# Eight items of other rows behind the own ones, and row tiles split further ahead in more places

## The edit

Eight items of other rows now lie behind the own ones, and eight ahead, not 4 and 12. The tile slots of the items are numbered anew for it. Loads of row tiles go into 6 slots, the two new ones in the place of the raw Wv. GpSimd makes the high part, the scaled tile and the low part of row tiles 0 to 3, one after the other, and the high parts of tiles 4 to 7, all before the first scaling of the probabilities; it then scales five batches, not three, before the next tile. VectorE makes low parts from tile 4 on. Tiles 0 to 18 have 11 places for their parts (8 of them in the region, two of the old ones and the third old one), and are split eight tiles ahead of the sums; from tile 22 on it is three places and three ahead, as before. The diff, cut to its core:

```diff
 FAR = -3.0e38
-LAST_OTHERS = 4
+LAST_OTHERS = 8
...
     PIECED = 3
-    FEEDS, EARLY = 4, 4
+    FEEDS, RAW, EARLY = 4, 6, 4
     RESB, BEHIND = 5, 2
...
     MASKS_AHEAD = 4
-    READY = 3
+    READY, AHEAD, SPREAD = 3, 8, 22
     EARLY_ITEMS = 24
...
                       for f in range(EARLY)]
+        early_parts = [split[:, 2 * x0 + s * 4 * C:2 * x0 + (s + 1) * 4 * C].rearrange("p (a t c) -> p a t c", a=2, t=2)
+                       for s in (*range(EARLY, 2 * EARLY), *range(EARLY))]
         p_row = region[:, p0:].rearrange("p (h v) -> p h v", h=OWN)
...
         x_tile = [(region[:, (s - SLOTS) * TILE:(s - SLOTS + 1) * TILE] if s >= SLOTS else
...
         wv_raw = resb[:, 0:KC]
+        raw_tile = [feed[:, s] for s in range(FEEDS)] + [resb[:, 2 * s:2 * s + 2] for s in range(RAW - FEEDS)]
         wv_high = sb("wv_high", [P, KC, C], F16)
...
         early_in = [sem(f"early_in{f}") for f in range(EARLY)]
-        feed_in = [sem(f"feed_in{s}") for s in range(FEEDS)]
+        feed_in = [sem(f"feed_in{s}") for s in range(RAW)]
         out_stored = [sem(f"out_stored{s}") for s in range(RESB)]
...
+        def item_slot(i):
+            return SLOTS + i if i < FIRST_SLOTS else (i - FIRST_SLOTS) % SLOTS
+
         def stat_slot(p):
-            return (p - (ITEMS - CACHED)) % CACHED
-
-        def item_slot(i):
-            return i if i < CACHED else (i - CACHED) % SLOTS
+            return item_slot((p - (ITEMS - CACHED)) % CACHED)
...
-            return i - CACHED if i < CACHED + SLOTS else i - SLOTS
-
+            return i - SLOTS
...
-            again = 0 if i < CACHED else (i - CACHED) // SLOTS + 1
+            again = max(i - FIRST_SLOTS, 0) // SLOTS
             eng.wait_ge(x_in[item_slot(i)], 16 * (stat_uses(item_slot(i)) + again))
...
+        def raw_slot(f):
+
+            return (f - EARLY) % RAW if f < ROW_PAIRS else (f - ROW_PAIRS) % FEEDS
+
         def tile_at(f):
-            return early_tile[f] if f < EARLY else feed[:, (f - EARLY) % FEEDS]
+            return early_tile[f] if f < EARLY else raw_tile[raw_slot(f)]
         def tile_in(f):
-            return early_in[f] if f < EARLY else feed_in[(f - EARLY) % FEEDS]
+            return early_in[f] if f < EARLY else feed_in[raw_slot(f)]
         def wait_tile(eng, f):
-            eng.wait_ge(tile_in(f), 16 if f < EARLY else 16 * ((f - EARLY) // FEEDS + 1))
+            eng.wait_ge(tile_in(f), 16 * sum(raw_slot(f2) == raw_slot(f) for f2 in range(EARLY, f + 1)) if f >= EARLY else 16)
+
+        def wait_split(eng, f):
+
+            if f < EARLY:
+                eng.wait_ge(x_early, f + 1)
+            else:
+                eng.wait_ge(x_ready, f - EARLY + 1)
+
...
         def pool_makes_both(f):
-            return f < READY or f < ROW_PAIRS and f % 3 == 0 or f >= ROW_PAIRS
+            return f < AHEAD or f < ROW_PAIRS and f % 3 == 0 or f >= ROW_PAIRS
...
+        PLACES = 2 * EARLY + 3
+
         def place_of(f):
+
+            if f < 2 * EARLY:
+                return early_parts[f]
+            if PLACES <= f < SPREAD - 3:
+                return early_parts[f - PLACES]
             return places[(f - ROW_PAIRS) % 3]
+
+        def room_ahead(t):
+
+            if t + AHEAD < SPREAD:
+                return [t + AHEAD]
+            return [t + READY] if SPREAD <= t + READY < ROW_PAIRS else []
...
-            if f < ROW_PAIRS:
-                if f >= 3:
-                    eng.wait_ge(y_done, 2 * (f - 3) + t + 1)
-            else:
+            if f >= ROW_PAIRS:
                 eng.wait_ge(y_done, sums_before(f - 2))
+            elif f >= SPREAD:
+                eng.wait_ge(y_done, 2 * (f - 3) + t + 1)
+            elif f >= PLACES:
+                first = f - PLACES if f < SPREAD - 3 else 2 * EARLY + (f - ROW_PAIRS) % 3
+                eng.wait_ge(y_done, 2 * first + 2)
+            elif f >= EARLY and f < 2 * EARLY:
+                eng.wait_ge(x_early, f - EARLY + 1)
...
                 tile_load(f)
-
-            for f in range(EARLY + FEEDS, ROW_PAIRS + FEEDS):
-                sp.wait_ge(x_ready, f - FEEDS + 1)
+            sp.wait_ge(wv_ready, KC)
+            for f in range(EARLY + FEEDS, EARLY + RAW):
+                tile_load(f)
+
+            for f in range(EARLY + RAW, ROW_PAIRS):
+                wait_split(sp, f - RAW)
+                tile_load(f)
+            for f in range(ROW_PAIRS, ROW_PAIRS + FEEDS):
+                wait_split(sp, f - FEEDS)
                 tile_load(f)
...
                 if f < TILES:
-                    sp.wait_ge(x_ready, f - FEEDS + 1)
+                    wait_split(sp, f - FEEDS)
...
             pool.wait_ge(q_turned, OWN_ITEMS)
-            for f in range(READY):
-                high(f)
-
             wide_mean = neg_mean.unsqueeze(2).broadcast_to([P, KC, P])
...
-            LEAD = 3
-            for b in range(LEAD):
+            for f in range(EARLY):
+                high(f)
+                pool.wait_ge(x_high_pool, f + 1)
+                nc.gpsimd.tensor_scalar(tile_at(f), tile_at(f), alpha, 1.0, ALU.mult, ALU.mult).then_inc(x_scaled, 1)
+                pool.wait_ge(x_scaled, f + 1)
+                nc.gpsimd.tensor_tensor(x_low(f), tile_at(f), x_high(f), ALU.subtract).then_inc(x_early, 1)
+            for f in range(EARLY, AHEAD):
+                high(f)
+
+            LEAD, FIRST_BATCHES = 3, 5
+            for b in range(FIRST_BATCHES):
                 scale(b)
-            for f in range(READY, ROW_PAIRS):
-                if (f - READY) % 2 == 0:
-                    scale((f - READY) // 2 + LEAD)
+            for f in range(AHEAD, ROW_PAIRS):
+                if f % 2 == 0:
+                    scale((f - AHEAD) // 2 + FIRST_BATCHES)
                 high(f)
...
                 high(f)
-            for b in range((ROW_PAIRS - READY + 1) // 2 + LEAD, ROW_BANKS + LEAD):
+            for b in range((ROW_PAIRS - AHEAD) // 2 + FIRST_BATCHES, ROW_BANKS + LEAD):
                 scale(b)
...
                 pe.wait_ge(p_ready, b + 1)
-                pe.wait_ge(x_ready, h // 2 + 1)
+                wait_split(pe, h // 2)
                 if h >= ROW_SUM_BANKS:
...
                 pe.wait_ge(p_ready, b + 1)
-                pe.wait_ge(x_ready, f + 1)
+                wait_split(pe, f)
                 pe.wait_ge(y_seeded, n + 1)
...
             high_probs(0)
+            act.wait_ge(q_turned, OWN_ITEMS)
             for f in range(ROW_PAIRS):
...
                     high_probs(f // 2 + 1)
-                if f + READY < ROW_PAIRS and not pool_makes_both(f + READY):
-                    high_row(f + READY)
+                for g in room_ahead(f):
+                    if not pool_makes_both(g):
+                        high_row(g)
                 keep_rows(f)
...
             part(nc.vector.tensor_tensor(shift2[:, OWN:2 * OWN], neg_m, other_top, ALU.subtract))
-            split_rows(0)
+            split_rows(EARLY)
             dve.wait_ge(join_act, 1)
...
             low_probs(0)
-            for f in range(1, READY):
+            for f in range(EARLY + 1, AHEAD):
                 split_rows(f)
...
                     low_probs(f // 2 + 1)
-                if f + READY < ROW_PAIRS:
-                    split_rows(f + READY)
+                for g in room_ahead(f):
+                    split_rows(g)
...
                 dve.wait_ge(wv_done, n + 1)
...
```

More of the change, by code:

```diff
@@ L93, in criss_cross_program @@
         assert (SLOTS - HEAD_SLOTS) * TILE <= PAIRS * H
-        assert FIRST_SLOTS * TILE <= T_Q and FIRST_OWN % 2 == 0 and LAST_OTHERS % 2 == 0
+        assert FIRST_SLOTS * TILE <= T_Q and FIRST_OWN % 2 == 0 and LAST_OTHERS % 2 == 0 and FIRST_OWN >= FIRST_SLOTS
         x_tile = [(region[:, (s - SLOTS) * TILE:(s - SLOTS + 1) * TILE] if s >= SLOTS else
@@ L219, in criss_cross_program @@
         x_high_pool = sem("x_high_pool")
+        x_early = sem("x_early")
+        x_scaled = sem("x_scaled")
         x_ready = sem("x_ready")
@@ L232, in criss_cross_program @@
         LATE = 2 * 16
+        def item_slot(i):
+            return SLOTS + i if i < FIRST_SLOTS else (i - FIRST_SLOTS) % SLOTS
         def stat_slot(p):
-            return (p - (ITEMS - CACHED)) % CACHED
-        def item_slot(i):
-            return i if i < CACHED else (i - CACHED) % SLOTS
+            return item_slot((p - (ITEMS - CACHED)) % CACHED)
         def item_before(i):
-            return i - CACHED if i < CACHED + SLOTS else i - SLOTS
-        assert FIRST_OWN >= CACHED
+            return i - SLOTS
         def stat_use(p):
@@ L282, in criss_cross_program @@
         assert LAST_OTHERS // 2 >= 2 and OWN_ITEMS % 2 == 0
+        def raw_slot(f):
+            return (f - EARLY) % RAW if f < ROW_PAIRS else (f - ROW_PAIRS) % FEEDS
         def tile_at(f):
-            return early_tile[f] if f < EARLY else feed[:, (f - EARLY) % FEEDS]
+            return early_tile[f] if f < EARLY else raw_tile[raw_slot(f)]
         def tile_in(f):
-            return early_in[f] if f < EARLY else feed_in[(f - EARLY) % FEEDS]
```

(17 more changed lines are left out.)

## The computation

```python
def _criss_cross(q, k, v):
    _, _, h, w = q.shape
    e_row = jnp.einsum('bchw,bchi->bihw', q, k)
    e_col = jnp.einsum('bchw,bcjw->bjhw', q, k)
    diag = jnp.eye(h, dtype=bool)[None, :, :, None]
    e_col = jnp.where(diag, -jnp.inf, e_col)
    attn = jax.nn.softmax(jnp.concatenate([e_row, e_col], axis=1), axis=1)
    a_row, a_col = (attn[:, :w], attn[:, w:])
    return jnp.einsum('bihw,bchi->bchw', a_row, v) + jnp.einsum('bjhw,bcjw->bchw', a_col, v)

# q, k, v = 1x1 convolutions (64, 64, 512 channels) of _gn(x); x is (4, 512, 128, 128) float32
x = x + _criss_cross(q, k, v)
```

## The kernel as it stood

| | us |
|---|---|
| device time, median of 3 runs | 545.44 |
| lowest and highest | 543.92 and 562.07 |
| the profiled execution's own time | 544.75 |
| span of its slowest core (core 5) | 543.2 |
| spans of the eight cores | 537.7 to 543.2 |

### Its profile

One profiled execution on the slowest core, in us unless ns is written; L12 is line 12 of the kernel. 1 busy time (PEld: TensorE's weight loads), 2 busy tenths in 40 slices (PEclk: granted clock), 3 DMA queues, 4 the chain that ended last, 5 costly groups with the idle time before them and its releaser, 6 DMA issues.

```text
span 543.2 us, 11916 instructions; the slowest of 8 cores (537.7 to 543.2 us)
## 1 busy us (share of the span) xinstructions
PE 403.3 (74%) x3984; PEld 247.7 (46%) x3984; DVE 405.4 (75%) x561; ACT 329.4 (61%) x631; POOL 208.9 (38%) x179
## 2 busy tenths in 40 slices
PE   0000000089999997998776769999999999999997
PEld 0000000073345542766675745555555555555553
DVE  0099978964457676688989889887877787797773
ACT  0000000003469999776677689888888888888882
POOL 0000000007064553418989984444434444453330
PEclk9999999999999999899999999999999999999999
DMA  7899999837998813601776858788788887888762
GB/s 216 307 335 340 344 339 340 271 106 230 330 343 305 282 62 75 237 2 40 234 231 217 230 173 220 245 233 238 226 233 233 233 235 233 231 238 231 232 203 86
DMA packets 33514, 124.11 MB, mean 228 GB/s; under 512 B 3760, under 2 KB 4528, under 8 KB 27184
## 3 DMA queue, kind: packets, MB, share of 16 engines
q1 hardware_dynamic: 31824, 121.65, 71.7%
q10 hardware_dynamic: 1632, 1.70, 1.2%
HBM read 106.56 MB, written 16.78 MB: 227 GB/s over the span
## 4 chain that ended last, share of the span: by engine, by line
PE 59%; DMA 14%; DVE 13%; ACT 6%; issue 5%; POOL 2%; ACTq 0%; DVEq 0%; POOLq 0%; SPq 0%
PE banks L647 20%; PE banks L492 10%; PE banks L651 10%; DVE region L872 8%; DMA tail<-x_chan_dram 6%; DMA scal<-bqk_dram 4%; PE banks L506 4%; DMA feed<-x_rows_dram 4%; PE banks L607 3%; PE banks L611 3%; PE banks L609 3%; ACT tail L747 3%; PE banks L467 2%; DVE parts L978 2%; POOL parts L429 1%
## 5 line engine op out<-in xcount | busy, mean ns | idle before, releaser
L429 POOL TENSOR_SCALAR parts<-feed,scal 128x1024 f16<-128x1024 f32 (+1 forms) x61 | 76.5, 1255 | 81.5 <-DMA feed<-x_cols_dram 77.6
L978 DVE SCALAR_TENSOR_TENSOR parts<-feed,scal,parts 128x1024 f16<-128x1024 f32 x61 | 93.0, 1529 | 7.4 <-POOL parts L429 6.8
L647 PE MATMUL banks<-wv_high,work 128*128 128x512 f16 x256 | 97.1, 379 | 0.4 <-ACT work L798 0.4
L647 PE MATMUL banks<-wv_low,work 128*128 128x512 f16 x256 | 97.0, 379 | 0.0
L607 PE MATMUL banks<-work,parts 128*128 128x64 f16 (+1 forms) x512 | 63.8, 201 | 16.3 <-DVE work L1048 6.5
L790 ACT ACTIVATE banks<-feed 64x512 f32<-64x512 f32 x128 | 75.4, 589 | 0.8
L473 PE MATMUL banks<-small,group_f 128*128 128x4 f32 x2 | 0.6, 352 | 94.7 <-DVE small L853 94.7
L780 ACT ACTIVATE banks<-region 128x512 f32<-128x512 f32 x64 | 68.3, 1068 | 1.7
L1066 DVE SCALAR_TENSOR_TENSOR resb<-banks,bias_out 128x512 f32<-128x512 f32 x64 | 44.1, 690 | 31.6 <-PE banks L651 30.7
L651 PE MATMUL banks<-wv_high,work 128*128 128x512 f16 x256 | 65.7, 379 | 0.0
L611 PE MATMUL banks<-work,parts 128*128 128x64 f16 (+1 forms) x512 | 63.8, 201 | 0.0
(11 more groups left out here) (149 smaller groups left out, 937.6 us busy)
## 6 DMA issues: line engine op xcount, KB each, us to landing
feed<-x_cols_dram SPq DMA_DIRECT2D x64, 512.0 KB, 5.3
region<-x_chan_dram SPq DMA_DIRECT2D x29, 1024.0 KB, 25.0
tail<-x_chan_dram SPq DMA_DIRECT2D x20, 1024.0 KB, 16.7
out_dram<-resb SPq DMA_DIRECT2D x64, 256.0 KB, 5.5
feed<-x_rows_dram SPq DMA_DIRECT2D x28, 512.0 KB, 4.6
region<-x_chan_dram SPq DMA_DIRECT2D x12, 256.0 KB, 17.7
region<-x_rows_dram SPq DMA_DIRECT2D x4, 512.0 KB, 8.0
resb<-wv_dram ACTq DMA_DIRECT2D x1, 1024.0 KB, 5.5
```

The source lines that it names most:

```text
L429: nc.gpsimd.tensor_scalar(x_high(f)[:, rows], tile_at(f)[:, rows], alpha, 1.0, ALU.mult, ALU.mult).then_inc(x_high_pool, 1)
L647: pe.matmul(out_bank[n % 3], y_high[n % 2][:, k * P:(k + 1) * P], right[:, k], start=False, stop=False, skip_group_check=True)
L978: nc.vector.scalar_tensor_tensor(out=low_parts_of, in0=x, scalar=alpha, in1=high, op0=ALU.mult, op1=ALU.subtract).then_inc(x_ready, 1)
```

## Timing with the edit

The kernel needs nearly the same time, 0.41% less.

The changed kernel takes 543.61 us (median of 14 runs) against 546.14 us for the kernel before beside it (14 runs). The ratio is 0.9959, with a 95% interval of 0.9944 to 0.9975: about 2 us faster (0.41%, 2.2 us), where 12 were forecast. Some executions of either kernel lay far above these medians, up to 606.84 us, with one die at a lower clock; a median given here counts them and a ratio leaves them out, so differences between kernels are best taken from the ratios.

What follows compares the result with a forecast made beforehand. The prediction took splitting by GpSimd and VectorE, not TensorE, to bound the row sums. It summed 11 + 1 + 1 - 1 for a slower start = 12 us, so 533 us expected, between 524 and 543.

Steps and rivals of the forecast that it cites:

- What bounds the row sums: Row sums: splitting by GpSimd and VectorE, which slow each other, sets 2.3 us a tile; TensorE is not the limit.
- The step that gave little to more ring slots: Row sums: six slots and eleven places let splitting run ahead, counted as only 1 us.
- 27 of 32 tiles at 2.3 us, so 11 us less: Row sums: early splitting in GpSimd's idle 17 us leaves 27 of 32 tiles at 2.3 us, about 11 us less.
- 1 us more for the places: Row sums: six slots and eleven places gain only 1 us, as the old three places rule from tile 22 on.
- GpSimd's chain before the first scaling: Ahead of the first scaling: GpSimd's early splitting takes 20 us plus 4.5, from 217 to 242, just where it scales today.
- the eight items bring 3 us: Start of the column scores: the last row exps finish under the projections, worth 3 us.
- the chain eat 2 of them: Before the first scaling: GpSimd's early splitting takes back 2 of the eight items' 3 us.
- a slower start cost 1: Start of the kernel: a slower start loses 1 us in the sum.
- VectorE's work on the column scores doubles GpSimd's chain: Column scores: GpSimd's 25 us double, first scaling at 267 instead of 243, kernel 557 us; slower was given 0.07.

## Afterwards

### Why the prediction was wrong

**The main cause.** The change takes real work out of the row sums, but hands back in two places what this gives. The first is the row sums themselves. Tile by tile, a turn of their loop sums one pair of rows. Tiles are split one per turn in turns 0 to 13, none in 14 to 18, and one per turn again. For each batch (two tiles) TensorE needs the low part of the probabilities from VectorE's queue, where it stands behind the low parts of the tiles, so TensorE cannot use a lead of eight tiles; it follows VectorE at some 2.2 us a tile, and around the empty turns VectorE and GpSimd idle (3.01 and 0.69 us busy in 9 us). With the same splits spread evenly over the turns, and nothing else changed, the kernel took 535.55 us instead of 543.61. The second place is the join of the two softmaxes. With eight items behind the own ones the column scores end 5.4 us earlier, and GpSimd's 24 us of early splitting keep the join from using it: with four steps of 1.3 us left out of that splitting the kernel took 538.87 us, and with the eight items alone, and nothing of the new splitting, 540.82. Even splits and a shorter chain were not run together.

**What bounds the row sums.** The prediction said splitting, by GpSimd and VectorE at 2.3 us a tile, and not TensorE. That held: from 252 to 283 us of the kernel before, both were busy for 29.4 of 31 us and TensorE for 23.3. The step that gave little to more ring slots held too: with four slots instead of six for the raw tiles the kernel took 544.15 us, a quarter of a per cent more.

**The step that failed: 27 of 32 tiles at 2.3 us, so 11 us less, and 1 us more for the places.** From GpSimd's first scaling of the probabilities to the last sum it took 73.7 us and not 76.0, so these 12 us came out as 2.3. The sum counted the work that is left and took it for the time, as if VectorE and TensorE were decoupled by the eleven places for split tiles. They are not: each turn takes the longer of VectorE's and TensorE's time, and a turn without a split saves only the difference. I had seen that the old three places rule from tile 22 on, and priced it as a smaller gain, not as an idle stretch before it. With the splits spread evenly the same stretch took 67.2 us, 8.8 less than before: most of the gain that was counted was there, and the program order gave 6.5 us of it back. The count itself was a little off as well: VectorE had 31 low parts to make in the row sums before, not 32, and now has 27.

**GpSimd's chain before the first scaling.** The prediction sized it at 24.5 us and put its end at 242, where the first scaling stood. It ran from 218.24 to 242.59 and the scaling came at 242.82, so the size was right as a whole; within it the four tiles that GpSimd splits wholly took 18.9 us and not 20 (the terms given for them add up to 18), and the four more high parts 5.4 and not 4.5. What was missed is what depends on it: the low part of tile 4 stands inside the join, waited 3.28 us for the chain and then took 2.06 us instead of 1.28. The prediction had the eight items bring 3 us, the chain eat 2 of them and a slower start cost 1, nothing in sum. The first scaling did stay where it was (242.90 and 242.82), but by luck of the sizes: 5.4 us were won and all of them eaten.

**The way to a slower kernel: VectorE's work on the column scores doubles GpSimd's chain, and the kernel takes 557 us.** It did not happen, though VectorE was 89% busy from 225 to 235 us: GpSimd's subtraction took 2.14 to 2.19 us in the column scores, and 2.13 us at 235.07, where VectorE was idle. What VectorE reads there comes from PSUM or from one buffer in SBUF, and its maxima took 0.68 us with GpSimd busy or idle. Where its instruction has two inputs in SBUF, as a low part has, it took 2.06 us beside GpSimd and 1.28 alone, and GpSimd's scaling took 2.00 us beside such low parts and 1.01 without them. The Trainium skill states this under GPSIMD Engine Reference, section 1 (Specifications), where the SBUF interfaces are shared with VectorE with "contention with DVE instructions in a 2-port perf mode or with two SBUF inputs"; this trace agrees for two SBUF inputs (2.06 against 1.28 us).

**The sum.** Forecast were 12 us, and 2.2 were measured (the ratio of 0.9959). Between the profiled executions, on the slowest core of each, the first scaling came 0.1 us earlier and the row sums behind it were 2.3 us shorter, so the last row sum was kept 2.4 us earlier; 1.0 us of this was lost again behind the row sums (225.3 us to the end of the span, before 224.3). Why is open. The first sum was kept 1.6 us later than before, which cost nothing: with four items behind the own ones instead of eight it was not late, and the last one again came 73.7 us after the first scaling.

### What to carry to other kernels

Running ahead helps only if the consumer can use up the lead. When the same engine queue makes both the thing that is ahead and something that the consumer needs each turn, as VectorE's queue did here, every turn costs the longer of the two engines' times; spread the work evenly over the turns, and let the lead shrink on the way, instead of doing all of it at the head and then running out of places.

Before filling an engine's idle stretch ahead of a join, ask what else shortens that stretch and which step of the join will now depend on it. Work moved ahead of a hand-over must be judged by what stands behind it in each queue: the same four high parts and one low part cost as much behind the first scalings, ahead of the second batch, as ahead of the join (544.70 us against 543.61).

Measure a stage from the step that releases it. By the first sum kept, the row sums looked 4.0 us shorter; by the scaling that releases them it was 2.3, and only that reached the end.

### What the runs showed of the hardware

- After 5.25 us without a matmul the granted clock stood at 0.50, the 1.2 GHz level, and the first transposes ran there too (eight in 1.92 us; at full clock four took 0.60 us). With the shorter chain TensorE stood still for 3.01 us, up to 248.06, and the clock from 248 to 250 us was 0.50 as well. In the changed kernel the first sum was kept 6.8 to 7.4 us after the first scaling on the eight cores; it was 5.3 to 5.4 us on all cores of the kernel before and of that with four items instead of eight behind the own ones, where the clock was 1.00. The last sum came no later for it.
- GpSimd's subtraction of two 128x1024 operands took 2.13 to 2.19 us, its scaling of 128x1024 by a scalar 1.12 to 1.16 us, float32 or float16 out.
- GpSimd did not slow every small instruction with both inputs in SBUF: of VectorE's 128x64 ones beside GpSimd in the join, two took 0.74 and 0.82 us and another 0.21, where each took 0.21 to 0.23 us without GpSimd.
